# First unit of the graph begun inside the first attention

**Profiler page.** The page is one execution under the profiler, slowest core; times in us unless marked ns, Lnnn a source line. Parts: engine busy times, 40 slices in busy tenths (PEclk is TensorE's granted clock), DMA queues, the critical chain, the costliest instruction groups (busy, mean ns, idle before and its releaser), DMA issues. The chain is left out here.

```text
span 3331.5 us, 49190 instructions
## 1 busy us (share of the span) xinstructions
PE 2998.8 (90%) x19007; PEld 1331.5 (40%) x19007; DVE 2418.4 (73%) x3094; ACT 2151.3 (65%) x2695; POOL 389.8 (12%) x330
## 2 busy tenths in 40 slices
PE   5699989989569999999999999999999999999994
PEld 4355555555323333333333333333333333333331
DVE  6656555554266688888888888888888888888853
ACT  1155555556313477777777777777777777777783
POOL 0000000000100011111111111111111111111114
PEclk9699999999755699999999999999999999999997
DMA  6000000000252244434444344434434444443302
GB/s 169 17 11 4 24 1 27 1 11 11 88 99 50 45 84 107 105 93 103 82 94 100 91 91 100 105 93 102 106 71 103 97 99 85 107 100 94 68 21 84
DMA packets 144224, 245.09 MB, mean 74 GB/s; under 512 B 56482, under 2 KB 92726, under 8 KB 140918
## 3 DMA queue, kind: packets, MB, share of 16 engines
q1 hardware_dynamic: 143414, 239.85, 32.2%
q10 hardware_dynamic: 576, 2.10, 0.2%
HBM read 165.00 MB, written 74.10 MB: 72 GB/s over the span
## 5 line engine op out<-in xcount | busy, mean ns | idle before, releaser
L1436 ACT ACTIVATE pt_b<-ps_max 128x1024 f32<-128x1024 f32 x1516 | 1493.1, 1024 | 436.1 <-PE ps_max L1287 431.8
L1469 DVE TENSOR_REDUCE mx_b<-ps_pair 128x2 f32<-128x1024 f32 (+1 forms) x1032 | 1245.6, 1207 | 243.9 <-PE ps_pair L1273 235.0
L1323 PE MATMUL ps_ctx<-pt_b,vs 128*32 128x512 f32 x6144 | 842.4, 621 | 3.8 <-ACT c_b L1425 3.5
L1469 DVE TENSOR_REDUCE mx_b<-ps_misc 128x1 f32<-128x512 f32 x1032 | 706.9, 685 | 163.9 <-PE ps_misc L1273 145.9
L1287 PE MATMUL ps_max<-qs,ks 50*128 50x512 f32 x3032 | 800.9, 443 | 3.6 <-DMA qs<-mpart 3.0
L1273 PE MATMUL ps_pair<-ks,qs 48*128 48x512 f32 x2040 | 557.7, 479 | 131.8 <-DVE mx_b L1469 104.2
L1287 PEld LDWEIGHTS ps_max<-qs,ks 50*128 50x128 f32 x3032 | 364.9, 190 | 341.0 <-ACT pt_b L1436 246.0
L1273 PE MATMUL ps_misc<-ks,qs 48*128 48x512 f32 x1032 | 482.2, 467 | 7.6 <-DVE mx_b L1469 0.6
L1273 PEld LDWEIGHTS ps_pair<-ks,qs 48*128 48x128 f32 x2040 | 226.9, 192 | 454.8 <-DVE mx_b L1469 395.2
L775 ACT ACTIVATE pt<-ps_max,cb 128x512 f32<-128x512 f32 x342 | 215.4, 684 | 236.0 <-PE ps_max L652 179.9
L1273 PEld LDWEIGHTS ps_misc<-ks,qs 48*128 48x128 f32 x1032 | 199.6, 193 | 360.9 <-DVE mx_b L1469 287.6
(11 more groups left out here) (181 smaller groups left out, 2382.6 us busy)
## 6 DMA issues: line engine op xcount, KB each, us to landing
partd<-part SPq DMA_DIRECT2D x24, 2048.0 KB, 9.1
qs<-partd SPq DMA_DIRECT2D x288, 128.0 KB, 5.7
ks<-partd SPq DMA_DIRECT2D x288, 128.0 KB, 6.7
xq<-node SPq DMA_DIRECT2D x24, 512.0 KB, 3.9
xk<-node SPq DMA_DIRECT2D x24, 512.0 KB, 4.8
xv<-node SPq DMA_DIRECT2D x24, 512.0 KB, 5.5
xf<-node SPq DMA_DIRECT2D x24, 512.0 KB, 4.7
node<-nt_b SPq DMA_DIRECT2D x48, 256.0 KB, 2.2
```

Source lines behind the costliest of these rows:

```text
L1323: ins = pe.matmul(psO[SLOT * i:SLOT * i + SLOT, :], vs[u % 2][:, kb, QUAD * (s // HALF_STEPS) + i], pt[:, (QUAD * S + i) % ENTRIES], start ...
L1436: act.activation(pt[:, e:e + 2].rearrange("p k n -> p (k n)"), at[:], ACT.Exp, scale=SCALE_B).then_inc(exp_done, 1)
L1469: nc.vector.tensor_reduce(mx2[:, at:at + n], (psP, psX)[p % 2][:, 0:CHUNK * n].rearrange("p (h n) -> p h n", h=n), AX.X, ALU.max).then_inc ...
```

**Starting point.**

| | us |
|---|---|
| median of 3 runs | 3316.85 |
| lowest, highest | 3299.77, 3317.97 |
| profiled execution, its time | 3333.32 |
| profiled execution, its span | 3331.5 |
| TensorE matmul busy | 2998.8 (90%) |
| VectorE busy | 2418.4 (73%) |
| ScalarE busy | 2151.3 (65%) |

**Computes.**

```python
x = x + attn(layernorm(x))              # dots = q k^T * 64**-0.5 + conv[:, clip(j - i, -10, 10) + 10]
x = x + graph(layernorm(x))
...
nodes = {-1: inputs}
for c in range(6):                       # unit = one node c of one batch row b
    nsrc = min(c + 1, 5)
    in_q, in_k, in_v = c - 1, c - nsrc, c - nsrc + nsrc // 2
    q = ew[c, 0] * (nodes[in_q] @ We[eq] + be[eq])
    k = ew[c, 1] * (nodes[in_k] @ We[ek] + be[ek])
    v = ew[c, 2] * (nodes[in_v] @ We[ev] + be[ev])
    nodes[c] = act_w[c] * mha(q, k, v, Wq[c], Wk[c], Wv[c], Wo[c]) + q
out = layernorm(nodes[5]) * ln_g + ln_b
```

**Change tried.** The graph's operand buffers (`qs`, `ks`, the buffers of the maxima and their semaphores) are allocated ahead of both stages, and the first attention's own operands live in them. Units 0 and 1 are projected in the last two halves (`unit project`), spilled to memory in two copies of `partd`, and stacked from the last half on. Unit 0's maxima, now in 64 pieces of 1024 columns, are computed among the last half's scores (40 of them, from step 3) and between the steps of the attention's last rows (24). The split of a projection is made by VectorE there, instead of by GpSimd. The graph starts at once with unit 0's scores; its values are projected in its third and fifth rounds.

```diff
+def stack_parts(sp, units, partd, w, q):
+    heads = slice(2 * q, 2 * q + 2)
+    for t, (a, b) in enumerate(TERMS):
+        for qk, dst, k in ((0, units.qs, a), (1, units.ks, b)):
+            src = partd[w % 2, :, qk, k].rearrange("(j r d) t -> r d j t", r=2, d=DV)
+            for odd in range(2):
+                at = P // 2 * odd + DV * t
+                sp.dma_start(dst[w % 2][at:at + DV, heads, :].bitcast(F32), src[odd][:, heads]).then_inc(units.stacked[q], D16)
 ...
 def first_attention(...)
-        kh, kl, qh, ql = ([sb(f"{n}_{q}", [P, 2, TOK], F32R) for q in range(2)] for n in ("kh", "kl", "qh", "ql"))
+        kh, kl = ([t[:, 2 * k:2 * k + 2] for t in units.ks] for k in range(2))
+        qh, ql = ([t[:, 2 * k:2 * k + 2] for t in units.qs] for k in range(2))
+        xu, wu = sb("xu", [P, TOK]), sb("wu", [P, WP_COLS])
 ...
+        UNIT_PJ = {(HALVES - 2, 7): (0, 0), (HALVES - 2, 11): (0, 1), (HALVES - 1, 5): (1, 0), (HALVES - 1, 9): (1, 1)}
+        FIRST_U, WITHIN = 3, 40
+        TAIL = (WITHIN, WITHIN + 7, WITHIN + 13, BLOCKS)
 ...
         def between(hh, s, k):
+            unit = UNIT_PJ.get((hh, s)) if k else None
+            early = [("unit project", *unit)] if unit else []
             if hh == LAST:
-                return []
+                n = 2 * (HALF_STEPS - FIRST_U)
+                first, last = (WITHIN * max(0, 2 * (s - FIRST_U) + k + e) // n for e in (0, 1))
+                return early + [("unit maxima", 0, p) for p in range(first, last)]
 ...
             @block.sync
+                def unit_stack(w, q):
+                    sp.wait_ge(s_ready, SCORES * (HALVES - 1 + w))
+                    sp.wait_ge(up_out, 2 * D16 * (w + 1))
+                    stack_parts(sp, units, partd, w, q)
 ...
             @block.tensor
+                def unit_maxima(p):
+                    if p % PIECES == 0:
+                        pe.wait_ge(units.stacked[p // PIECES], STACK)
+                    to = slot("unit maxima", 0, p)
+                    slot_free("unit maxima", 0, p)
+                    pair, qb, kc = p // (BLOCKS // 4), p // 2 % KB, p % 2
+                    for odd in range(2):
+                        rows = slice(P // 2 * odd, P // 2 * odd + MROW_B)
+                        ins = pe.matmul(to[:, CHUNK * odd:CHUNK * odd + CHUNK], units.qs[0][rows, pair, P * qb:P * qb + P],
+                                        units.ks[0][rows, pair, CHUNK * kc:CHUNK * kc + CHUNK], start=True, stop=True)
+                    ins.then_inc(um_ready, 1)
 ...
                 contexts(LAST, HALF_STEPS - 1)
                 pe.wait_ge(ft_copied, LAST)
+                unit_turn(0)
+                for p in range(TAIL[0], TAIL[1]):
+                    unit_maxima(p)
+                pe.wait_ge(units.mt_copied, 1)
                 output(LAST)
+                for p in range(TAIL[1], TAIL[2]):
+                    unit_maxima(p)
                 pe.wait_ge(fo_copied, HALVES)
                 turn_rows(LAST)
+                for p in range(TAIL[2], TAIL[3]):
+                    unit_maxima(p)
+                pe.wait_ge(ft_copied, HALVES)
+                unit_turn(1)
 ...
             @block.vector
                 inverses_turned(g)
+                for p in range(TAIL[0], TAIL[1]):
+                    unit_maxima(p)
                 rows_out(LAST)
+                for p in range(TAIL[1], TAIL[2]):
+                    unit_maxima(p)
                 rows_norm(LAST)
+                for p in range(TAIL[2], TAIL[3]):
+                    unit_maxima(p)
 ...
 def graph(...)
-        FIRST_PLAN = {**PLAN, 28: ("turn", 0, 1)}
-        del FIRST_PLAN[2]
+        FIRST_PLAN = {**PLAN, 2: ("values", 0, 0), 4: ("values", 0, 1)}
 ...
-            todo = ([(0, p) for p in range(AHEAD, NM)] if u == 0 else []) + [(u + 1, p) for p in range(NM)]
+            todo = [(u + 1, p) for p in range(NM)]
 ...
             @block.tensor
-                for n in range(PJ):
-                    project(0, n, free[n])
-                for n in range(2):
-                    pe.wait_ge(pj_copied, n + 1)
-                    values(0, n, free[n])
-                for p in range(AHEAD):
-                    maxima(0, p)
 ...
-                pe.wait_ge(minus_in, 8 * D16)
                 for u in range(UNITS):
                     unit(u)
```

More of the change, by code:

```diff
@@ L14 @@
+from collections import namedtuple
 from contextlib import ExitStack
@@ L48 @@
 ENTRIES = 3 * QUAD
-BLOCKS = 2 * PIECES
 NODES = 6
@@ L61 @@
 D16 = 16
+Units = namedtuple("Units", "qs ks mx2 mx m32 mpart stacked mx_final mt_ready mt_copied mp_done mrow")
+STACK = 4 * len(TERMS) * D16
+MROWS_B = 4 * D16
+BLOCKS = 2 * PIECES
 def edges():
@@ L159, in prelude @@
 def prelude(nc, psM, psS, psX, sid, exchange, x_rows, conv, conv_rev, ew, act_w, We, be, Wq, Wk, Wv, Wo, ident,
-            xnt, ext, wpd, wvd, wfd, tabS, tabM):
+            xnt, ext, wpd, wvd, wfd, tabS, tabM, units):
     EDGES, EDGE = edges(), We.shape[0]
@@ L188, in prelude @@
         wfs = sb("wfs", [P, NODES, WF_COLS])
-        tabf = sb("tabf", [P, 4, 2, HEADS // 2, WIN])
+        tabf = [t[:].bitcast(F32).rearrange("p i n -> p (i n)")[:, 0:HEADS * WIN].rearrange("p (b j n) -> p b j n", b=2, j=QUAD)
+                for t in units.qs + units.ks]
         exch = sb("exch", [P, P])
@@ L486, in between @@
             first, last = (PIECES * min(max(0, 2 * (s - FIRST_M) + k + e), n) // n for e in (0, 1))
-            return [("maxima", hh + 1, p) for p in range(first, last)]
+            return early + [("maxima", hh + 1, p) for p in range(first, last)]
         ROUNDS = [("project", 0, n) for n in range(PJ_A)] + [("maxima", 0, p) for p in range(PIECES)]
@@ L492, in first_attention @@
                 ROUNDS += [("score", hh, n)] + between(hh, n // 2, n % 2)
+        ROUNDS += [("unit maxima", 0, p) for p in range(WITHIN, BLOCKS)]
         AT = {kind: r for r, kind in enumerate(ROUNDS)}
@@ L540, in load_rows, with unit_load, unit_spill, unit_minus @@
                     sp.dma_start(x1[:], x_rows[b, :, BPC * c:BPC * c + BPC]).then_inc(xr_in, D16)
+                def unit_load(w):
+                    if w:
+                        sp.wait_ge(up_ready, 2 * w)
+                    else:
+                        sp.dma_start(wu[:], wpd[0]).then_inc(u_in, D16)
+                        sp.wait_ge(stored, NCHUNK * D16 * 2)
+                    sp.dma_start(xu[:], node[w]).then_inc(u_in, D16)
+                def unit_spill(w, qk):
+                    sp.wait_ge(up_low, 2 * w + qk + 1)
+                    sp.dma_start(partd[w, :, qk], part.bitcast(F32)).then_inc(up_out, D16)
+                def unit_stack(w, q):
+                    sp.wait_ge(s_ready, SCORES * (HALVES - 1 + w))
+                    sp.wait_ge(up_out, 2 * D16 * (w + 1))
+                    stack_parts(sp, units, partd, w, q)
+                def unit_minus(w):
+                    sp.wait_ge(s_ready, SCORES * (HALVES - 1 + w))
+                    for odd in range(2):
+                        for k in range(2):
+                            at = P // 2 * odd + MROW_B + k
+                            sp.dma_start(units.ks[w][at:at + 1].bitcast(F32).rearrange("o i (t n) -> o (i t) n", n=P),
+                                         minus[0:QUAD * KB].bitcast(F32)).then_inc(minus_in, D16)
                 def batch(b):
+                    if b == BATCH - 1:
+                        unit_load(0)
                     if b:
@@ L550, in batch @@
                     load_rows(NCHUNK * b)
+                    if b == BATCH - 1:
+                        unit_spill(0, 0)
+                        unit_spill(0, 1)
+                        unit_load(1)
                     maxima(2 * b + 1)
+                    if b == BATCH - 1:
+                        unit_stack(0, 0)
+                        unit_stack(0, 1)
+                        unit_minus(0)
+                        unit_spill(1, 0)
+                        unit_spill(1, 1)
                     x1_store(NCHUNK * b)
@@ L562, in _ @@
                     batch(b)
+                send_maxima_rows(sp, units, 0, 0)
+                unit_stack(1, 0)
                 x1_store(BATCH * NCHUNK - 1)
+                unit_stack(1, 1)
                 node_store(BATCH * NCHUNK - 1)
+                unit_minus(1)
+                send_maxima_rows(sp, units, 0, 1)
+                sp.wait_ge(minus_in, 8 * D16)
                 sp.wait_ge(x1_out, BATCH * NCHUNK * D16)
@@ L579, in slot_free, with unit_project, unit_turn @@
                         pe.wait_ge(mx_done, PIECES * hh + n + 1)
-                    else:
-                        pe.wait_ge(pj_low, PJ_A * hh + n + 1)
+                    elif kind == "project":
+                        pe.wait_ge(pj_low, PJ_A * hh + n + 1)
+                    elif kind == "unit project":
+                        pe.wait_ge(up_low, 2 * hh + n + 1)
+                    else:
+                        pe.wait_ge(um_done, n + 1)
+                def unit_project(w, qk):
```

(101 more changed lines are left out.)

105 lines of the change are left out of this document (43 added, 62 removed).

**Predicted.** The prediction took the stretch as bound by a chain, then by TensorE's clock: 37 us from the earlier start and some 25 from unit 0's pieces make 62, plus about 8 for the clock, giving 3247 us, range 3195 to 3283.

**Effect.** New time over old: 0.9727, so faster.

| | us |
|---|---|
| median of 4 runs after | 3215.15 (3212.84 to 3224.36) |
| median of 4 runs before, beside them | 3308.31 (3294.50 to 3317.97) |
| ratio | 0.9727, 95% interval 0.968 to 0.9774 |
| profiled execution after, its time and its span | 3224.36, 3222.5 |

A second measurement gave 3216.46 us and 0.9716 (0.9674 to 0.9758). The gain is 93 us by the medians; the two profiled executions lie 109 us apart, since the one of before took 3333.32 us, 15 more than the longest of its four runs. So differences between these two profiles come out some 16 us larger than those of the medians.

What follows compares the result with a forecast made beforehand.

Steps and rivals of the forecast that it cites:

- The start of the graph: Between the first attention's end and unit 0: the graph's first exponential comes near 945 us instead of 982.5, 37 us earlier.
- 25 us more in the last half: First attention's last half: the added pieces lie on TensorE's path, about 25 us, estimated from halves of 92 and 64.
- 2 for projections: On TensorE's path ahead of the graph: the moved projections add 2 us.
- the end of the tail: Behind the last half: 24 reductions take 29 us of VectorE, partly hidden behind the last rows' chain; it ends near 932.
- The pieces that unit 0 no longer carries: Graph's unit 0: it loses the pieces it still had to do, some 25 us at the low clock.
- 8 more for the clock itself: Low-clock stretch: about 8 us more gained because less work is left for the low clock.
- a similar busy stretch: After the tail: the clock still falls and returns after this; staying at 1.00 would bring the gain near 120 us.
- The slower rival: Last half and unit 0: late stacked rows make TensorE wait, both run at 0.50, ending near 3337 us; slower: chance 0.04.

**Why the prediction was right in direction, and where it was short.**

The change took the kernel from 3308.31 to 3215.15 us, where 3247 was forecast. The main cause is that the graph's first unit is reached earlier and then holds only the work of an ordinary unit: in the profiles its first exponential came at 956.2 us instead of 982.5, and from there to the third round of unit 1 ("unit 0" below) it took 96 us instead of 175.5.

- **The start of the graph: right in kind, and in size partly by luck.** The forecast put the first exponential near 945 us, with about 25 us more in the last half, 2 for projections and the end of the tail near 932. In two profiles of the changed kernel it came at 956.2 and 944.3. The last half, from the turn of its maxima to its last contexts, took 98 us in both instead of 67.7, which is 30 more. (The 92 and 64 us from which the forecast estimated its 25 differ by 28.) The halves ahead of it took 1.6 us more in the second profile, as forecast, but 12.6 in the first. The tail, from the last contexts to the graph's first instructions, took 42 us in both, where the forecast's sum leaves 40. From there to the first exponential it took 4.5 us, where the sum leaves 13; that gave back all that the attention had cost beyond the forecast in the second profile, and about half of it in the first.
- **The pieces that unit 0 no longer carries: mis-sized, and this is the step that failed.** The forecast gave 25 us for TensorE's work at the low clock and 8 more for the clock itself, because it took the low clock of unit 0 as given: the clock would fall in the tail and come back "after a similar busy stretch". It did fall, to 0.50 at about 914 us, but it was back at 1.00 by 970, some 13 us after the first exponential, not a hundred. Unit 0 was 80 us shorter in the profiles, whose two executions differ by 16 us more than the medians. By the medians, with the start 26 to 38 us earlier, the other 55 to 67 of the 93 us lie there, where the forecast has 33.
- **What kept the clock low before was not the idle gap alone: the crowded unit brings the clock down even without one.** With added matmuls that kept TensorE at a mean clock of 0.98 in the 50 us ahead of unit 0, the old kernel took 1.0003 of its time, and the clock fell among unit 0's scores all the same. With 39 us of idle time put ahead of unit 0, the changed kernel took 38.6 us more by the medians, and the clock came back as fast as without. With all of unit 0's own maxima computed ahead, 39 pieces taken out, the old kernel took 0.9951 of its time, 16 us less, though its first exponential came 39 us later: unit 0 took 111 us instead of 175.5, and its first 48 us still ran at the low clock. With the added matmuls as well, the clock stayed at 1.00 and unit 0 took 90. So the unit with 125 pieces brings the clock down whichever way TensorE arrives; with 86 pieces the way it arrives matters, by 21 us in the profiles and 7 by the ratios, whose intervals overlap.
- **How the crowded unit loses time.** 125 pieces at a mean of 0.95 us (1207 and 685 ns on the page) are 118 us of VectorE, an estimate, against the 90 that unit 0 took with 86 pieces at full clock. By that estimate at least 28 us of the 80 are plain work, and the rest, at most about 50, goes with the clock; of the 55 to 67 by the medians at most 27 to 39 do. No run holds the 125 pieces at full clock.

The windows of the kernel before show how it swings (PE, PEld, DVE, ACT, POOL busy, PEclk, DMA share, GB/s):

```profile
1000.00:1050.00 50.00, 47.64 (x150) 17.36 (x147) 30.13 (x34) 19.92 (x24) 5.06 (x4) 0.50 0.17 24
1080.00:1090.00 10.00, 8.04 (x51) 2.91 (x43) 9.45 (x11) 6.66 (x9) 0.00 (x0) 1.00 0.06 15
1090.00:1100.00 10.00, 8.26 (x49) 3.05 (x49) 8.88 (x13) 6.21 (x8) 0.00 (x0) 1.00 1.04 135
1100.00:1110.00 10.00, 8.96 (x36) 3.30 (x36) 7.34 (x9) 3.60 (x5) 1.72 (x2) 0.64 0.16 27
1110.00:1160.00 50.00, 47.96 (x172) 17.21 (x172) 31.08 (x37) 21.09 (x24) 2.99 (x3) 0.50 0.12 39
```

At 1.00 VectorE sets the pace (9.45 of 10 us) and TensorE waits for it; the clock then falls again, and TensorE becomes the slow one. This second fall shows in both profiles with 125 pieces in unit 0 (the old kernel as it was, and with the added matmuls) and in none of the six with 86.

- **The weaving into the last half: worth 24 to 35 us.** With the 40 pieces put behind the scores instead of among them, the changed kernel took 3250.13 us; in the profiles the graph started 19 us later than in the changed kernel's second one, and unit 0 took 16 us more. The larger step is what else the change moves, the early projections and restacking above all: from the old kernel with unit 0's pieces computed ahead of it (0.9951) to that one (0.98) it is 50 us. No run takes this step apart.
- **The slower rival** (the stacked rows come late, TensorE waits in the last half and the clock falls there) did not come about: in the first profile the waits of TensorE from 700 to 1180 us hold none for these rows. The last half did lose a little otherwise. In the timeline after, the inverse of the denominators stands behind a reduction on VectorE, GpSimd behind the inverse, and TensorE behind GpSimd:

```profile
873.87 1.22 DVE L1067 TENSOR_REDUCE mx_b<-ps_max 128x2 f32<-128x1024 f32 x1
875.00 0.70 DVE L1027 STREAM_TRANSPOSE rec_a<-wide_a 128x512 f32<-128x512 f32 x1
875.78 1.26 POOL L1163 TENSOR_TENSOR cn_a<-c_a,rec_a 128x512 f32<-128x512 f32 x1 [41.27 <-DVE rec_a L1027]
877.12 1.26 POOL L1165 TENSOR_TENSOR cn_a<-cn_a 128x512 f32<-128x512 f32 x1
...
878.53 2.04 PE L797 MATMUL ps_misc<-wo_a,cn_a 128*128 128x128 f32 x8 [5.61 <-POOL cn_a L1165]
```

That wait of 5.61 us was followed by a clock of 0.64 in 880 to 890 us.

What stays open is which property of the crowded unit pulls the clock down: the number of pieces, TensorE's waits for VectorE, or the 3 us wait for the maxima's rows at its start. Bursts of transfers stand near the falls too (a DMA share of 1.04 in 1090 to 1100 us of the kernel before, and the clock falls at 1103), but the changed kernel had a share of 0.95 in 1020 to 1030 us and stayed at 1.00. Why a unit with 86 pieces ran 13 to 15 us at the low clock in three profiles, some 48 in two and none in one is not explained either. The unit's content does not decide it: with the 40 pieces put behind the attention's scores, unit 0 ran the same matmuls at the same distances as in the changed kernel up to the moment when the clock rose there, 13 us after the first exponential, and its clock rose after 48. What the six have ahead of the unit differs, and no run takes that apart.

**What to carry to other kernels.**

When work is to be moved out of a stage, look first at what the stage is limited by while that work is in it: here the first unit carried 125 reductions in place of an ordinary unit's 86, and the shorter unit gave more (55 to 67 us by the medians) than the earlier start did (26 to 38). The last piece of the stage before, where an engine has slack, is a place to put them: that was worth 24 to 35 us. And price a low clock by the unit it falls on, with the work it will hold afterwards, not as a fixed stretch that stays: the same work in unit 0 ran 13 us at the low clock in one kernel and 48 in another.

**What the runs showed of the hardware.**

TensorE's clock did not come back by busy time alone. In 1000 to 1050 us of the kernel before TensorE was busy for 47.64 of 50 us and stayed at 0.50, the level of 1.2 GHz, and with the 40 pieces put behind the attention's scores it was busy for 10.00 of every 10 us from 970 to 1010 us at 0.50; in the changed kernel it was back at 1.00, 2.4 GHz, within 15 us of the first exponential. The Trainium skill says (TensorE: Matmul & The Clock Gate, "Part 1: The HAM clock gate") that "the default state is throttled, and activity releases the throttle". The changed kernel agrees with that, and the two stretches at 0.50 do not, if activity is the busy time of the profile; there the measurement decides.

That busy time is a poor gauge here. TensorE was busy for 47.64 us with 150 matmuls at 0.50, and for 48.65 us with 298 at 1.00 in the old kernel with unit 0's pieces computed ahead and TensorE kept busy. The Trainium skill warns of this (Trainium Kernel Development and Optimization, "Performance Expectations"): matmul busy time is a bad metric for how close a kernel is to its roofline (the most that the chip allows), because matmuls are pipelined. These two rows agree that it says little: the count of matmuls tells the two apart, the busy time does not.
